# Two sorts of a graph kernel: part of each permutation's columns by indirect stores instead of one-hot products

## The chip, the cores and the metric

The kernel runs on one core of one Trainium2 chip. A core has five engines with instruction streams of their own: TensorE (PE in the profile; its weight loads are PEld), VectorE (DVE), ScalarE (ACT), GpSimd (POOL) and SyncE (SP), and sixteen DMA engines that move data between HBM and the on-chip memory SBUF. TensorE writes to PSUM. The engines wait for each other by semaphores. The metric is the device time of one execution in microseconds (us); lower is better.

## The reference

Four graph layers run one after the other on 6250 nodes of 128 features, over the same list of 100,000 edges (`src`, `dst`). What every layer needs is a sum over edges into their target node; this is the third layer's:

```
h = features * rsqrt(deg_out)[:, None]
agg = segment_sum(h[src], dst, num_segments=n)
agg = agg * rsqrt(deg_in)[:, None]
out = relu(agg @ weight + bias)
```

The edges come as two lists of integers. `dst` happens to be sorted, and the kernel does not use it: it sorts the edges itself, on the chip.

## The kernel before

The program is a chain of stages, and each ends with a barrier of all engines (`end_phase`): two sorts of the edges, lists for adjacency tiles, the first layer's node products, an edge pass (`diff`), node work, two edge passes with attention (`att0`, `att1`), and three dense products with the stored adjacency tiles. The change touches the sorts, the first 1478 us.

**What a sort does.** Nodes are in 49 tiles of 128. The edges lie as 128 partitions x 784 columns (EC = 784; sort 1) or, behind the first sort, 128 x 832 (STEPS = 832; sort 0). A sort puts the edges into 832 steps of 128, so that a step holds edges of one tile. Sort 1 runs first, sort 0 takes its result. For each sort `o` VectorE runs, in this order:

- `payload(o)`: packs an edge into one integer `CODE`, and its low ten bits and the rest into the float tiles `PAYA` and `PAYB`;
- `rank(o)`: with TensorE, gives each edge its place in the sorted order: 49 compares and 49 predicated copies. Its last lines split the place into a partition (the low seven bits, `LOWI`, as float `PPR`) and a step (`HIGHI`, as float `SPR`), and then signal `slots`;
- `build_columns(o)`: for each column of 128 edges the one-hot of its steps, `OHS` (128 x 832, half precision, line 1473), and twice the one-hot of its partitions times the payload, `OHP` (128 x 128, line 1475). Of the odd columns ScalarE makes the second `OHP` (`lift_columns`). TensorE multiplies them (`permute`, line 733, four matmuls of 416 columns a column) and adds all columns up in PSUM (`SUMS`): each place of the 128 x 832 result gets one edge's payload, unused places stay 0. The one-hots are in a ring of eight columns; a turn of the three loops is one ring, in two halves, with the semaphores `built`, `lifted` and `permuted`;
- `merge(o)`: waits for the last `permuted`, joins both halves of the payload out of PSUM into the integers `RANKI` and takes `IDX[o]` and `LO[o]` from them.

All of this is one chain: `payload(0)` needs what `merge(1)` made. GpSimd makes constants at the very start (lines 615 to 631) and then stands at the barrier until both sorts are done; SyncE loads the edges (lines 498, 500) and the first attention layer's weights (`load_l1(0)`), and stands there too. GpSimd's indirect DMA is used later, in the edge passes (line 666): each instruction gathers 128 table rows by a list of 128 places.

Of the kernel before, what the change touches and what calls it, by code (L numbers as in the profile page):

```python
# [15 lines left out]
I32 = mybir.dt.int32  # L16
ALU = mybir.AluOpType
# [3 lines left out]
P = 128  # L21
N, E, D = 6250, 100000, 128
HEADS, HD, FF, DZ = 8, 16, 512, 64
NT = -(-N // P)
# [8 lines left out]
TWIN = 64  # L33
# [4 lines left out]
GTURNS = STEPS // PB // 4  # L38
COLS = [STEPS, EC]
RING = 8  # L40
HALF = RING // 2
assert all(c % RING == 0 for c in COLS) and NT <= TWIN
VALID = 1 << 20
# [31 lines left out]
def wait(eng, s, what, value, slot=None):  # L75

    if isinstance(value, int) and value <= 0:
        return
    eng.wait_ge(s[what] if slot is None else s[what][slot], value + s.base[what])
# [25 lines left out]
def build(nc, a, out, debug=None):  # L105
    with ExitStack() as ctx:
# [8 lines left out]
        tab_kv = nc.dram_tensor("tab_kv", (NT * P, 2 * D), F32, kind="Internal").ap()  # L115
        tab_x = nc.dram_tensor("tab_x", (NT * P, D), F32, kind="Internal").ap()
        adj_all = nc.dram_tensor("adj", ((NW + 2) * P, NT * W4), F32, kind="Internal").ap()
        adj = adj_all.rearrange("(g p) (j w) -> g p j w", p=P, w=W4)
# [69 lines left out]

        Xf = X[:, :, :].rearrange("p t d -> p (t d)")
        LOK, DREL, KEEP = (Xf[:, i * SLOTS:(i + 1) * SLOTS] for i in range(3))  # L190
        at = 3 * SLOTS
# [71 lines left out]
        def end_phase(eng, key):  # L263

            n = phase[key] = phase.get(key, 0) + 1
            eng.drain().then_inc(phase_done, 1)
            eng.wait_ge(phase_done, ENGINES * n)
# [30 lines left out]
        def heads(ap):  # L298
# [10 lines left out]
            built="one_hots_built", permuted="columns_permuted", apart="distances_ready",  # L309
            lifted="one_hots_lifted").items()}  # L310
        sort_step = [sem(f"sort_step{o}") for o in range(2)]
        sort = [Events(sort_sems), Events(sort_sems)]
        sort[1].base = dict.fromkeys(sort_sems, 0)
        sort[0].base = {k: 1 if k in ("startp", "startt", "based", "ge", "tiles", "slots") else
                        2 * COLS[1] // RING if k in ("built", "permuted") else
                        COLS[1] // 2 if k in ("apart", "lifted") else NT for k in sort_sems}
        PASSES = ["diff", "att0", "att1"]
# [155 lines left out]
        def _(sp):  # L473
# [22 lines left out]
            for ids, dst in ((a["src"], SRCI), (a["dst"], DSTI)):  # L496
                for first, last in ((0, 112), (112, EFULL)):
                    sp.dma_start(dst[first:last, 0:EC], ids[first * EC:last * EC].rearrange("(p c) -> p c", c=EC))\
                        .then_inc(edges_in, 16)
                sp.dma_start(dst[EFULL:EFULL + 1, 0:EREST],  # L500
                             ids[EFULL * EC:E].rearrange("(p c) -> p c", c=EREST)).then_inc(edges_in, 16)
            load_l1(0)
            end_phase(sp, "sp")
            sp.wait_ge(x_pad, 1)
# [102 lines left out]
        def _(pool):  # L607
            n = [0]

            def step(ins):  # L610
                n[0] += 1
                ins.then_inc(const_step, 1)
                pool.wait_ge(const_step, n[0])
# [4 lines left out]
            nc.gpsimd.memset(EPS[:, :], 1e-5)  # L618
            nc.gpsimd.memset(MASK, 1.0)
            step(nc.gpsimd.memset(BEFORE, 1.0))  # L620
            step(nc.gpsimd.iota(IOTA[:, :], [[1, P]], base=0, channel_multiplier=0,
# [9 lines left out]
            nc.gpsimd.affine_select(out=MASK, in_=MASK, compare_op=ALU.is_gt, fill=0.0,  # L631
                                    base=N, pattern=[[-P, NT]], channel_multiplier=-1).then_inc(const_ready, 1)
            end_phase(pool, "pool")
            nc.gpsimd.iota(IOTAK, [[1, ITEMS]], base=0, channel_multiplier=0,
# [51 lines left out]
        def _(pe):  # L686
# [34 lines left out]
            def permute(o):  # L721

                s, n = sort[o], COLS[o] // RING
                w = STEPS // 2
# [384 lines left out]
        def _(act):  # L1109
# [21 lines left out]
            def lift_columns(o):  # L1131

                s, n = sort[o], COLS[o] // RING
                wait(act, s, "slots", 1)
# [226 lines left out]
        def _(dve):  # L1361
# [28 lines left out]
            def rank(o):  # L1390
# [60 lines left out]
                m.link(V.tensor_copy(SPR[:, 0:c], HIGHI[:, 0:c]))  # L1451
                dve.sem_inc(s["slots"])

            def payload(o, key, value):
# [10 lines left out]
            def build_columns(o):  # L1465

                s, n = sort[o], COLS[o] // RING

# [16 lines left out]
            def merge(o):  # L1485

                s, m = sort[o], chain[o]
                wait(dve, s, "permuted", 2 * (COLS[o] // RING))
                codes = RANKI.rearrange("p (k n) -> p k n", k=2)
                m.link(copied(RANK.rearrange("p (k n) -> p k n", k=2), halves(SUMS[:, 0:1024], STEPS)))  # L1490
                m.link(V.scalar_tensor_tensor(codes, halves(SUMS[:, 1024:2048], STEPS), float(1 << LOW),
                                              RANK.rearrange("p (k n) -> p k n", k=2), ALU.mult, ALU.add))
                V.tensor_single_scalar(IDX[o][:, :], RANKI, (1 << 13) - 1, ALU.bitwise_and)
                m.link(V.tensor_single_scalar(HIGHI, RANKI, 13, ALU.logical_shift_right))
                m.link(V.tensor_scalar(LO[o][:, :], HIGHI, float(-P), None, ALU.add))
# [515 lines left out]
```

## Time and profile before

| | us |
|---|---|
| median of three runs | 8468.13 (8445.93 to 8473.32) |
| profiled execution, whole | 8482.69 |
| its span, first to last instruction | 8481.0 |
| permutation of sort 1, `slots` to the end of `merge`'s second instruction | 605.5 |
| permutation of sort 0, the same | 653.55 |

The page's first part gives the busy time of each engine, the second the span in 40 slices of 212 us with the busy share in tenths. The sorts fill the first seven slices. A table of stretches then gives each engine's busy time between two moments, and the timeline the single instructions there. A VectorE instruction's time overlaps the next one's by some 0.08 us, so the spacing of the starts is the price, not the time of one.

### The profile page before, as it was taken

Reading aid. Unit: us, or ns where it says so; the run is one execution under the profiler, and the core shown is the slowest. Engines: PE = TensorE matmul, PEld = TensorE weight load, DVE = VectorE, ACT = ScalarE, POOL = GpSimd, SP = SyncE. Lnnn points to the kernel's source line nnn. Section 1 sums busy time; section 2 is a strip of 40 time slices with the busy share of each in tenths; the row PEclk is TensorE's granted clock in tenths of the full one; section 3 lists DMA queues with packets and bytes.
Section 4 is the critical chain, followed back from the end, with each engine's and each line's share of the span. In section 5 each row is a group of like instructions: output and inputs, shape, how many; then the busy total and the mean of one; then the engine's idle time right before and its main releaser. Section 6 shows DMA issues by size and latency. Waiting matters only on the chain. (4 is left out here: it accounts for less than half of the span.)

```text
span 8481.0 us, 132579 instructions
## 1 busy us (share of the span) xinstructions
PE 6196.2 (73%) x30617; PEld 4078.2 (48%) x30618; DVE 4867.1 (57%) x14510; ACT 3176.2 (37%) x6201; POOL 2488.8 (29%) x2518
## 2 busy tenths in 40 slices
PE   7997999567777764656666665565655579999998
PEld 3443444355555554444444454444444454444433
DVE  8999888666666656666666646666666540100000
ACT  2552555255555532444444442444444330000000
POOL 0000000266566510555555501555555400000000
PEclk9999999699888886777777786777777789999999
DMA  0000000244444431545555511444444517777799
GB/s 15 0 0 0 0 0 6 64 141 140 135 136 136 134 70 48 162 158 163 161 162 161 159 26 57 147 149 149 149 148 145 134 44 291 289 273 288 286 385 388
DMA packets 445521, 1166.23 MB, mean 138 GB/s; under 512 B 93566, under 2 KB 156606, under 8 KB 413148
## 3 DMA queue, kind: packets, MB, share of 16 engines
q1 hardware_dynamic: 336652, 891.04, 28.3%
q0 software_dynamic: 106496, 272.79, 12.9%
q8 instruction: 67, 1.10, 0.1%
q10 hardware_dynamic: 2256, 0.89, 0.0%
q14 instruction: 50, 0.41, 0.0%
HBM read 759.01 MB, written 404.15 MB: 137 GB/s over the span
## 5 line engine op out<-in xcount | busy, mean ns | idle before, releaser
L666 POOL DMA_INDIRECT ACC<-tab_kv,STAGE x1664 | 1626.1, 977 | 2085.0 <-DVE SCR L1732 729.9
L1187 ACT ACTIVATE PS<-PS,X 128x512 f32<-128x512 f32 x1456 | 967.1, 664 | 1308.8 <-remote 704.4
L872 PE MATMUL PS<-ITEM 128*128 128x512 f16 x1456 | 661.6, 454 | 819.8 <-ACT PS L1187 655.7
L733 PE MATMUL PS<-Q 128*128 128x416 f16 x6464 | 1174.9, 340 | 93.0 <-DVE Q L1475 93.0
L1679 DVE TENSOR_TENSOR ACC<-ACC,PS 128x137 f32 (+1 forms) x2288 | 749.6, 328 | 777.9 <-remote 354.1
L860 PE MATMUL PS<-SCR 128*128 128x137 f32 x3328 | 675.0, 361 | 584.2 <-DVE ACC L1679 477.6
L666 POOL DMA_INDIRECT SCR<-tab_h,STAGE x832 | 842.3, 1012 | 616.8 <-PE PS L864 304.2
L860 PEld LDWEIGHTS PS<-SCR 128*128 128x128 f32 x3328 | 568.6, 248 | 757.9 <-DVE ACC L1679 607.6
L733 PEld LDWEIGHTS PS<-Q 128*128 128x128 f16 x6464 | 611.6, 98 | 656.4 <-issue 197.6
L1028 PE MATMUL PS<-ACC,Q 128*128 128x512 f32 (+3 forms) x2548 | 843.7, 576 | 56.2 <-DMA ACC<-adj 56.0
L842 PE MATMUL PS<-Q,SCR 128*128 x4992 | 819.7, 316 | 86.4 <-issue 75.9
L842 PEld LDWEIGHTS PS<-Q,SCR 128*128 128x128 f32 x4992 | 755.9, 225 | 228.6 <-issue 206.3
L1473 DVE TENSOR_SCALAR Q<-Y,ACC 128x832 f16<-128x832 f16 x1616 | 696.1, 431 | 124.2 <-PE PS L733 123.9
L1174 ACT ACTIVATE SCR<-PS 128x512 f32<-128x512 f32 x624 | 373.1, 598 | 967.0 <-PE PS L832 376.5
L1475 DVE TENSOR_SCALAR Q<-SCR,ACC 128x128 f16<-128x128 f16 x2424 | 677.4, 308 | 0.0
L872 PEld LDWEIGHTS PS<-ITEM 128*128 128x128 f16 x1456 | 156.4, 107 | 979.9 <-issue 490.7
L1028 PEld LDWEIGHTS PS<-ACC,Q 128*128 128x128 f32 (+1 forms) x2548 | 328.8, 165 | 511.7 <-issue 430.3
L1192 ACT ACTIVATE X<-PS 128x512 f32<-128x512 f32 x936 | 558.3, 596 | 5.4 <-DMA adj<-X 5.4
L1140 ACT ACTIVATE SCR<-SCR,ACC 128x128 f16<-128x128 f16 x808 | 318.1, 394 | 644.1 <-PE PS L733 432.0
L1687 DVE TENSOR_SCALAR ITEM<-IOTA,X 128x512 f16<-128x512 f16 x1456 | 544.2, 374 | 0.4 <-issue 0.4
L1028 PE MATMUL PS<-ACC,Y 128*128 128x512 f32 (+1 forms) x1274 | 525.9, 571 | 1.4 <-DMA ACC<-adj 1.1
L832 PE MATMUL PS<-IDENT,SCR 128*128 128x128 f32 x2496 | 476.9, 326 | 2.5 <-ACT SCR L1174 2.5
(291 smaller groups left out, 7776.9 us busy)
## 6 DMA issues: line engine op xcount, KB each, us to landing
ACC<-adj SPq DMA_DIRECT2D x252, 1792.0 KB, 6.8
adj<-X SPq DMA_DIRECT2D x936, 256.0 KB
adj<-ITEM SPq DMA_DIRECT2D x520, 256.0 KB
ACC<-tab_kv,STAGE POOLq DMA_INDIRECT x1664
SCR<-tab_h,STAGE POOLq DMA_INDIRECT x832
tab_kv<-SCR SPq DMA_DIRECT2D x14, 896.0 KB, 4.1
ACC<-adj SPq DMA_DIRECT2D x21, 448.0 KB, 3.7
tab_h<-SCR SPq DMA_DIRECT2D x7, 448.0 KB, 3.0
```

Source lines behind the costliest of these rows:

```text
L666: nc.gpsimd.indirect_dma_start(G[:, q, j, 0:w], None, table, bass.IndirectOffsetOnAxis(STAGE[:, u, q * S4 + j:q * S4 + j + 1], 0))\
L733: ins = nc.tensor.matmul(SUMS[:, at:at + w], OHP[:, u, k, :], OHS[:, u, q * w:(q + 1) * w], start=first and u == 0, stop=last and u == RIN ...
L842: ins = nc.tensor.matmul(R[1][:, (u % 2) * 512 + j * P:(u % 2) * 512 + (j + 1) * P], OHT[:, u % 2, j, :], Qf[:, bass.ds(tiles[j] * D, D)], ...
L860: ins = nc.tensor.matmul(dst, oh, M[:, u % 2, j, :], start=True, stop=True)
L872: nc.tensor.matmul(CLASS_SUM[k % 2], OHS1[:, k % ring, :], OHD[:, k % ring, :], start=False, stop=True, skip_group_check=True).then_inc(ad ...
L1028: ins = nc.tensor.matmul(banks[g % 2][half:half + w, 0:width(g)], rows[:, t, :], TILES3[m % 3][:, j, 0:width(g)], start=t < halves, stop=t ...
L1187: nc.scalar.activation(CLASS_SUM[(k + 1) % 2], CLASS_SUM[k % 2], ACT.Copy, scale=KEEP[:, bass.ds(i, 1)])\
L1192: nc.scalar.activation(STG[k % ring], CLASS_SUM[k % 2], ACT.Copy).then_inc(ad["out"], 1)
L1473: V.tensor_scalar(OHS[:, u, :], IOTAS16[:, 0:STEPS], SPR[:, at], None, ALU.is_equal)
L1475: ins = V.tensor_scalar(OHP[:, u, k, :], IOTA16, PPR[:, at], pay[:, at], ALU.is_equal, ALU.mult)
L1679: V.tensor_tensor(dst, dst, SUMS[:, at:at + w], ALU.add).then_inc(s["acc"], 1)
L1687: V.tensor_scalar(OHD[:, k % ring, :], IOTA512[:, :], DREL[:, bass.ds(i, 1)], None, ALU.is_equal)\
```

## The change

Of sort 1's 784 columns the first 480 go through one-hot products as before (60 turns of the ring instead of 98), of sort 0's 832 the first 512 (64 turns instead of 104). For the other 304 and 320, VectorE computes `PLACE`, the index partition x 832 + step (or, for the padding without a place, an index behind the result), and GpSimd stores `CODE`, one column of 128 integers per instruction, to these places in a table in HBM, `placed[o]`. The tables are cleared by SyncE at the start. When all stores of a sort have landed, SyncE loads the table's first half as a 128 x 832 tile, `PLACED`, and `merge` adds it to what the products gave. The tiles `PLACE`, `PLACED` and `APPENDIX` lie in `X`, which is unused then.

```
+PROD_COLS = [512, 480]
...
+        placed = [nc.dram_tensor(f"placed{o}", (2 * P * STEPS, 1), I32, kind="Internal").ap() for o in range(2)]
...
+        PLACE, PLACED, APPENDIX = (Xf[:, i * STEPS:(i + 1) * STEPS] for i in range(3))
+        PLACE, PLACED = PLACE.bitcast(I32), PLACED.bitcast(I32)
...
+            rows = [table[0:P * STEPS, :].rearrange("(p c) one -> p (c one)", c=STEPS) for table in placed]
+            sp.wait_ge(placed_zero, 1)
+            for o in range(2):
+                sp.dma_start(rows[o], PLACED).then_inc(places_cleared, 16)
             load_l1(0)
+            for o in (1, 0):
+                wait(sp, sort[o], "scattered", 16 * (COLS[o] - PROD_COLS[o]))
+                if o == 0:
+                    wait(sp, sort[0], "slots", 1)
+                sp.dma_start(PLACED, rows[o]).then_inc(sort[o]["back"], 16)
             end_phase(sp, "sp")
...
             nc.gpsimd.memset(MASK, 1.0)
+            nc.gpsimd.memset(PLACED, 0).then_inc(placed_zero, 1)
+            nc.gpsimd.iota(APPENDIX, [[1, STEPS]], base=P * STEPS, channel_multiplier=STEPS,
+                           allow_small_or_imprecise_dtypes=True)
...
+            def scatter(o):
+
+                s = sort[o]
+                wait(pool, s, "places", 1)
+                for c in range(PROD_COLS[o], COLS[o]):
+                    nc.gpsimd.indirect_dma_start(placed[o], bass.IndirectOffsetOnAxis(PLACE[:, c:c + 1], 0),
+                                                 CODE[:, c:c + 1], None).then_inc(s["scattered"], 16)
+
+            pool.wait_ge(places_cleared, 32)
+            for o in (1, 0):
+                scatter(o)
             end_phase(pool, "pool")
...
-                s, n = sort[o], COLS[o] // RING
+                s, n = sort[o], PROD_COLS[o] // RING
...
                 dve.sem_inc(s["slots"])
+                first = PROD_COLS[o]
+                m.link(V.scalar_tensor_tensor(PLACE[:, first:c], LOWI[:, first:c], float(STEPS), HIGHI[:, first:c],
+                                              ALU.mult, ALU.add))
+                V.tensor_tensor(PLACE[:, first:c], PLACE[:, first:c], APPENDIX[:, first:c], ALU.min).then_inc(s["places"], 1)
...
-                wait(dve, s, "permuted", 2 * (COLS[o] // RING))
+                wait(dve, s, "permuted", 2 * (PROD_COLS[o] // RING))
                 codes = RANKI.rearrange("p (k n) -> p k n", k=2)
...
+                wait(dve, s, "back", 16)
+                m.link(V.tensor_tensor(RANKI, RANKI, PLACED, ALU.add))
```

The line of `s, n` changes so in `permute`, `lift_columns` and `build_columns` alike.

GpSimd's stream at the end of its constants, before (`SCR` and `IOTA` are the tiles of the constants, `ACC` the first tile behind the barrier):

```order
L619 MEMSET NODE 128x49
L620 MEMSET SCR 128x128
L621 ISA
L621 IOTA IOTA 128x128 [waits const_step]
L623 IOTA SCR 128x832 [waits const_step]
...
L631 AFFINE_SELECT NODE<-NODE 128x49 [waits const_step]
L634 IOTA ACC 128x1420 [waits phase_done]
```

and now (`X` holds the new tiles; `ACC` in the stores is `CODE`):

```order
L636 MEMSET NODE 128x49
L637 MEMSET X 128x832
L638 ISA
L638 IOTA X 128x832
L640 MEMSET SCR 128x128
L641 IOTA IOTA 128x128 [waits const_step]
L643 IOTA SCR 128x832 [waits const_step]
...
L651 AFFINE_SELECT NODE<-NODE 128x49 [waits const_step]
L659 DMA placed<-ACC,X 212992x1 [waits places_ready,places_cleared]
L659 DMA placed<-ACC,X 212992x1 x303
L659 DMA placed<-ACC,X 212992x1 [waits places_ready]
```

Two instructions of 832 columns stand ahead of the constants, and 624 stores between them and the barrier. SyncE's stream between the edge loads and the barrier, now:

```order
L508 DMA ACC<-in_dst 1x432
L513 DMA placed<-X 128x832 [waits placed_zero]
L513 DMA placed<-X 128x832
L484 DMA WL<-in_Wpos 128x128
...
L492 DMA B1T<-in_b1t 128x4
L519 DMA X<-placed 128x832 [waits codes_scattered]
L519 DMA X<-placed 128x832 [waits slots_ready,codes_scattered]
L497 DMA Q<-in_x 128x48x128 [waits x_pad,phase_done]
```

The two clearing stores stand behind the edge loads and ahead of the weights, the two read backs behind all loads; before, line 500's load was followed by the weights and these by the barrier. VectorE's stream at the end of sort 1's loop, before:

```order
L1481 COMPARE_AND_BRANCH
L1366 TENSOR_SCALAR ACC<-PS 128x832 [waits columns_permuted]
L1491 SCALAR_TENSOR_TENSOR ACC<-PS,ACC 128x832 [waits sort_step1]
L1493 TENSOR_SCALAR IDX<-ACC 128x832 [waits sort_step1]
```

and now:

```order
L1517 COMPARE_AND_BRANCH
L1398 TENSOR_SCALAR ACC<-PS 128x832 [waits columns_permuted]
L1527 SCALAR_TENSOR_TENSOR ACC<-PS,ACC 128x832 [waits sort_step1]
L1530 ISA ACC<-ACC,X 128x1664 [waits codes_back,sort_step1]
```

The add of `PLACED` stands, with the wait for the read back, between the sum's two instructions and the first use of the result.

## Rows read from the trace of the kernel before

**Rows 1.** Page, parts 1 and 2: busy time by engine; 40 slices, tenths.

```profile
span 8481.0 us, 132579 instructions
PE 6196.2 (73%) x30617; PEld 4078.2 (48%) x30618; DVE 4867.1 (57%) x14510; ACT 3176.2 (37%) x6201; POOL 2488.8 (29%) x2518
...
POOL 0000000266566510555555501555555400000000
```

**Rows 2.** Stretches: start:end, length, busy by engine (count), TensorE clock, DMA share, GB/s.

```profile
108.70:714.20 605.50, 570.12 (x3136) 294.06 (x3136) 550.84 (x1963) 329.29 (x784) 0.00 (x0) 0.99 0.00 0
822.20:1475.75 653.55, 604.82 (x3328) 317.50 (x3328) 577.70 (x2083) 349.36 (x832) 0.00 (x0) 0.99 0.00 0
```

**Rows 3.** Groups by line, sort 1's stretch: busy us, mean ns, idle before, releaser.

```profile
L733 PE MATMUL PS<-Q 128*128 128x416 f16 x3136 | 570.1, 340 | 40.3 <-DVE Q L1475 40.3
L1473 DVE TENSOR_SCALAR Q<-Y,ACC 128x832 f16<-128x832 f16 x784 | 337.8, 431 | 51.6 <-PE PS L733 51.4
L1475 DVE TENSOR_SCALAR Q<-SCR,ACC 128x128 f16<-128x128 f16 x1176 | 328.4, 308 | 0.0
```

**Rows 4.** Timeline, VectorE, one turn of each sort: start us, us, instruction, [idle before].

```profile
400.63 0.44 DVE L1473 TENSOR_SCALAR Q<-Y,ACC 128x832 f16<-128x832 f16 x1
...
403.95 0.44 DVE L1473 TENSOR_SCALAR Q<-Y,ACC 128x832 f16<-128x832 f16 x1 [0.51 <-PE PS L733]
...
406.74 0.44 DVE L1473 TENSOR_SCALAR Q<-Y,ACC 128x832 f16<-128x832 f16 x1
...
1455.21 0.43 DVE L1473 TENSOR_SCALAR Q<-Y,ACC 128x832 f16<-128x832 f16 x1
...
1458.70 0.44 DVE L1473 TENSOR_SCALAR Q<-Y,ACC 128x832 f16<-128x832 f16 x1 [0.68 <-PE PS L733]
...
1461.42 0.43 DVE L1473 TENSOR_SCALAR Q<-Y,ACC 128x832 f16<-128x832 f16 x1
```

**Rows 5.** Timeline, the end of sort 1's permutation, the start of ranking.

```profile
712.07 1.02 DVE L1366 TENSOR_SCALAR ACC<-PS 128x832 f32<-128x832 f32 x1 [3.11 <-PE PS L733]
...
724.83 10.46 PE L695 MATMUL PS<-Y,SCR 128*128 128x416 f16 x44 [12.80 <-DVE Y L1396]
```

**Rows 6.** Timeline, GpSimd's gathers in the edge pass `diff`.

```profile
1618.93 0.95 POOL L666 DMA_INDIRECT SCR<-tab_h,STAGE  x1 [0.30 <-issue]
1620.19 0.95 POOL L666 DMA_INDIRECT SCR<-tab_h,STAGE  x1 [0.30 <-issue]
...
1652.10 1.18 POOL L666 DMA_INDIRECT SCR<-tab_h,STAGE  x1 [9.47 <-PE PS L864]
...
2166.97 1.06 POOL L666 DMA_INDIRECT SCR<-tab_h,STAGE  x1 [0.30 <-issue]
2168.34 0.94 POOL L666 DMA_INDIRECT SCR<-tab_h,STAGE  x1 [0.30 <-issue]
```

**Rows 7.** Timeline, VectorE's compares beside gathers, edge pass `diff`.

```profile
1944.10 0.34 DVE L1687 TENSOR_SCALAR ITEM<-IOTA,X 128x512 f16<-128x512 f16 x1
...
2040.61 0.95 POOL L666 DMA_INDIRECT SCR<-tab_h,STAGE  x1 [0.30 <-issue]
...
2040.93 0.25 DVE L1686 TENSOR_SCALAR ITEM<-IOTA,X 128x128 f16<-128x128 f16 x1
2041.09 0.58 DVE L1687 TENSOR_SCALAR ITEM<-IOTA,X 128x512 f16<-128x512 f16 x1
```

**Rows 8.** DMA issues: out<-in, queue, count, size, median us to landing.

```profile
tab_h<-SCR SPq DMA_DIRECT2D x7, 448.0 KB, 3.0
...
ITEM<-in_x SPq DMA_DIRECT2D x3, 448.0 KB, 4.0
```

**Rows 9.** Timeline, the first 11 us: GpSimd's constant, VectorE's wait for the edges.

```profile
1.94 0.82 POOL L623 IOTA SCR<- 128x832 f32 x1
...
9.26 0.57 DVE L1457 TENSOR_SCALAR ACC<-ACC 128x784 int32<-128x784 int32 x1 [4.16 <-DMA ACC<-in_dst]
9.86 0.98 DVE L1458 SCALAR_TENSOR_TENSOR ACC<-ACC 128x784 int32<-128x784 int32 x1
```

More of the change, by code:

```diff
@@ L39 @@
 COLS = [STEPS, EC]
+PROD_COLS = [512, 480]
 RING = 8
 HALF = RING // 2
-assert all(c % RING == 0 for c in COLS) and NT <= TWIN
+assert all(c % RING == 0 and k % RING == 0 for c, k in zip(COLS, PROD_COLS)) and NT <= TWIN
 VALID = 1 << 20
@@ L309, in build @@
             built="one_hots_built", permuted="columns_permuted", apart="distances_ready",
-            lifted="one_hots_lifted").items()}
+            lifted="one_hots_lifted", places="places_ready", scattered="codes_scattered",
+            back="codes_back").items()}
+        places_cleared, placed_zero = sem("places_cleared"), sem("placed_zero")
         sort_step = [sem(f"sort_step{o}") for o in range(2)]
@@ L313, in build @@
         sort[1].base = dict.fromkeys(sort_sems, 0)
-        sort[0].base = {k: 1 if k in ("startp", "startt", "based", "ge", "tiles", "slots") else
-                        2 * COLS[1] // RING if k in ("built", "permuted") else
-                        COLS[1] // 2 if k in ("apart", "lifted") else NT for k in sort_sems}
+        sort[0].base = {k: 1 if k in ("startp", "startt", "based", "ge", "tiles", "slots", "places") else
+                        2 * PROD_COLS[1] // RING if k in ("built", "permuted") else
+                        PROD_COLS[1] // 2 if k in ("apart", "lifted") else
+                        16 * (COLS[1] - PROD_COLS[1]) if k == "scattered" else 16 if k == "back" else
+                        NT for k in sort_sems}
         PASSES = ["diff", "att0", "att1"]
@@ L1131, in lift_columns @@
             def lift_columns(o):
-                s, n = sort[o], COLS[o] // RING
+                s, n = sort[o], PROD_COLS[o] // RING
                 wait(act, s, "slots", 1)
@@ L1465, in build_columns @@
             def build_columns(o):
-                s, n = sort[o], COLS[o] // RING
+                s, n = sort[o], PROD_COLS[o] // RING
                 def column(it, u, first):
```

## The prediction

> **What bounds the kernel now.** I read the page's busy table and slices first. No engine is busy throughout [rows 1]: the limits differ by stage, so the change has to be priced in its own stage. GpSimd does nothing in the first seven of the 40 slices [rows 1]. The sorts lie there. The table of stretches then isolates the two permutations: from the moment a sort's places are ready (`slots`) to the first instruction of its `merge` that needs the whole sum, 605.5 us for sort 1 and 653.55 us for sort 0, 1259.05 us together, at full TensorE clock, with GpSimd at 0.00 and DMA at 0.00 [rows 2]. Before and behind them stand chained stages, and nothing else of the program runs beside them, so a microsecond saved in either stretch is one saved at the end.
>
> Inside a stretch, the groups by line show TensorE busy 570 us of 605.5 and VectorE with its two lines 338 + 328 us; VectorE waits 51 us for TensorE, TensorE 40 us for VectorE [rows 3]. They pace each other: one turn of eight columns takes 406.74 - 400.63 = 6.11 us in sort 1 and 1461.42 - 1455.21 = 6.21 us in sort 0; VectorE pauses 0.51 and 0.68 us in it and works without a gap otherwise [rows 4]. 98 turns x 6.11 = 598.8, and the stretch up to VectorE's first merge instruction at 712.07 lasts 603.4 [rows 2, 5]: 4.6 us are filling and draining. The two merge instructions behind it take the other 2.1 us. Sort 0: 104 x 6.21 = 645.8 of 653.55 - 2.1 = 651.4, 5.6 us over. So the stretch is columns times a price, and fewer columns shorten it in proportion.
>
> **The change, part by part.** *What goes.* 304 of 784 columns (38 turns) and 320 of 832 (40 turns) are no longer built or multiplied. With 60 turns the loop of sort 1 is 60 x 6.11 + 4.6 = 371.2 us, with 64 turns that of sort 0 is 64 x 6.21 + 5.6 = 403.0 us. Alone, this would free 232.2 + 248.4 = 480.6 us.
>
> *What comes instead, on GpSimd.* 304 and 320 indirect stores of 128 codes each, in the same stretches. The trace has no indirect store; the nearest rows are the gathers, also one list of 128 places per instruction. Back to back they start 1620.19 - 1618.93 = 1.26 us apart, 0.95 of it the instruction and 0.30 idle (1.25 in most rows; gathers of 512 B and 1 KB rows have the same median, so size does not set it) [rows 6]. That is the lower end. The upper end is the 1.18 us that a gather takes after a wait, 1.18 + 0.30 = 1.48 [rows 6]. I take 1.37 us: 2168.34 - 2166.97, a gather of 1.06 us whose whole life lay under half-precision VectorE instructions [rows 6]. Sort loops are such instructions without a pause, so that row is nearest. It gives 304 x 1.37 = 416.5 us and 320 x 1.37 = 438.4 us.
>
> *The ends of that path.* Two VectorE instructions make PLACE before the stores can start; one of that kind over 784 columns takes 0.98 us [rows 9], over 304 about 0.4, so 0.8 for both (2.0 at most). Behind the last store stand its landing and the read back of PLACED (416 KB) by SyncE: a store of 448 KB lands 3.0 us after its issue, a load of 448 KB 4.0 us [rows 8], 7.0 together; then the new add in `merge`, 1.0 us by the merge's other full-width instruction [rows 5]. The two older merge instructions run ahead of the wait and are covered. GpSimd's path is 0.8 + 416.5 + 7.0 + 1.0 = 425.3 us in sort 1 and 0.8 + 438.4 + 7.0 + 1.0 = 447.2 us in sort 0.
>
> *VectorE's path beside it.* Rows show that GpSimd can hold a VectorE instruction up: the 128x512 half-precision compare took 0.34 us at 1944.10, and 0.58 us at 2041.09, where it began 0.48 us into a gather [rows 7]. If each store cost the loop these 0.24 us, less the pauses of 0.51 and 0.68 us per turn that take up part of it, sort 1 needs 371.2 + 304 x 0.24 - 60 x 0.51 = 413.6 and sort 0 403.0 + 320 x 0.24 - 64 x 0.68 = 436.3 us; with 0.8 for PLACE, the two merge instructions (2.1) and the add, 417.5 and 440.2. Below GpSimd's path in both; without any hold-up 375.1 and 406.9. GpSimd ends last, and TensorE and VectorE will sit idle for some 10 to 50 us before each merge.
>
> *The sum.* 605.5 - 425.3 = 180.2 and 653.55 - 447.2 = 206.4, together 386.6 us. The profiled execution took 8482.7 us (span 8481.0): it becomes 8096. The median of the three runs is 8468.1, 14.6 lower; I take the same gain off it: **8082 us**. At 1.25 us per store, and no hold-up, the gain is 216.7 + 244.8 = 461.5 (8007); at 1.48 us it is 146.8 + 171.2 = 318 (8150).
>
> *Edits that I cost at nothing.* GpSimd's MEMSET and IOTA of 128x832 delay its constants by about 1.6 us (an IOTA of this width took 0.82 us), but VectorE waits 4.16 us for the edge lists anyway [rows 9]; with that cover gone it is 1.6 us. SyncE's two clearing stores stand in its queue behind the edge loads and ahead of the layer's weights, which nothing needs before the sorts end; should they slow the last edge load, it is 3 us at most (one store's landing). On SyncE only the phase end stands behind the two new waits, on GpSimd the phase end behind the stores; on VectorE everything stands behind the wait for `back`, which is why it is in the sum. That TensorE idles longer before sort 0's ranking is nothing new: its first rank matmul follows a gap of 12.80 us already [rows 5].
>
> *A rule against this change.* The rows above show hold-ups of 0.1 us on the gather and 0.24 us on VectorE [rows 6, 7]. The Trainium skill, page "SBUF — State Buffer", section "SBUF: two separate sides", says that GpSimd cannot write a DMA's descriptors while VectorE runs an instruction in a two-port mode, and the page gives 620 ns alone against 3100 ns overlapped. By its figure, as an estimate, a store would start every 3.4 us during the loops and the time would be near 8500. The rows here show the direction and not the size; the mechanism is the third rival.
>
> **The rivals.**
> *1. The stores are limited by the DMA engines, not by GpSimd.* No row shows 4-byte writes to scattered HBM addresses; for it speaks that every store has 128 of them, against it that the engines are idle in these stretches [rows 2]. The gain is gone when a store takes (605.5 - 8.8) / 304 = 1.96 us in sort 1 and 2.01 in sort 0. In the middle, at 1.7 us: 525.6 and 552.8 us, gain 180.7, **8287 us**. The Trainium skill, "DMA: Bandwidth & Descriptors", section "Specifications", has transfers under 512 B done as read-modify-write; no run here shows what that costs.
>
> *2. GpSimd is undisturbed*, at 1.25 us a store or a little less: **8007 us**, or 7991 where its path falls under VectorE's own (605.5 - 375.1 and 653.55 - 406.9, gain 477).
>
> *3. VectorE keeps GpSimd out (slower).* If a store only gets through in a pause of VectorE's loop, one per turn, 60 go out during sort 1's loop and 244 after it at 1.25: 0.8 + 371.2 + 305 + 8.0 = 685.0 us, 79.5 more than now; sort 0: 0.8 + 403.0 + 256 x 1.25 + 8.0 = 731.8, 78.3 more. The time is **8626 us**. It decides from about 3.0 us per store within the loop on: there 371.2 / 3.0 = 124 stores are hidden and the 180 left take 225 us, which brings back 605.5. For it: VectorE's instructions follow each other with no gap between pauses. Against it: the compare of 2041.09 stood right behind that of 2040.93, and still it was the one that was stretched, while the gather at 2040.61 took its usual 0.95 us [rows 7]. The page named above describes this mechanism; here it is priced by rows alone.
>
> *4. It does not do what it says:* the columns shrink but the two paths end where they end now, 8468; it needs a store of 2.0 us exactly and is only the seam between 1 and 3.
>
> **How the numbers follow.** Forecast (1.25 to 1.48 us a store) 0.68; rival 1 (1.48 to 1.95) 0.15; rival 2 below the forecast's end 0.03; rival 3, or DMA engines so slow that a store takes over 2.0 us, 0.12; rival 4 0.02. The forecast's own range is 8007 to 8150. For 8 in 10 it goes down to 7985 (rival 2) and up to 8260, a store of 1.66 us, which takes in nearly half of rival 1. Within 0.3% (25 us, about what a measurement of this kernel can tell from no change) lies only rival 4: faster 0.86, same 0.02, slower 0.12.
>
> **What would show it.** In the changed kernel's table of stretches the two permutations should last about 425 and 447 us, with GpSimd's indirect stores 1.37 us apart, VectorE's turn a little above 6.11 us, and VectorE's longest wait in `merge`, for the read back, 10 to 50 us. A spacing of 1.25 makes it rival 2; instructions of 0.95 us with gaps well over 0.30, or a landing long after the last store, point to rival 1; stores of several us each inside the loop and 1.25 behind it are rival 3. Wrong at the root would be a stretch that keeps its length though its columns are gone, or time lost behind the sorts.

## The result, and the profile after

The changed kernel takes 8790.9 us (median of eight runs, 8783.8 to 8796.4) against 8475.6 us for the kernel before on the same chip: ratio 1.0376, 95% interval 1.0359 to 1.0394. The forecast was 8082. The change costs 315 us instead of bringing 387.

The page of the changed kernel (the tenths are shares of 40 slices, as in [rows 1]):

```profile
span 8772.7 us, 122531 instructions
...
PE 5776.5 (66%) x28121; PEld 3839.9 (44%) x28122; DVE 4445.7 (51%) x12956; ACT 2911.3 (33%) x5577; POOL 3102.8 (35%) x3144
...
PE   4159415957777775566666665555556569999998
...
DVE  5059504966666665666666655666666651110000
...
POOL 3720372026666660155555520455555500000000
PEclk7579757978989897787777777777777779999999
```

GpSimd now works in slices 1 to 7, as forecast, and exactly there TensorE and VectorE all but stop: each sort shows a 1 beside GpSimd's 7 and a 9 behind it. Behind the sorts nothing is lost up to the first gather of the edge pass, which starts 309 us later (1926.3 against 1617.2). The table of stretches cuts each permutation at the last store:

```profile
core 0: us, PE busy (x) PEld busy (x) DVE busy (x) ACT busy (x) POOL busy (x), PEclk, DMA share, GB/s
108.50:512.00 403.50, 61.69 (x208) 26.45 (x208) 37.72 (x132) 21.73 (x52) 300.48 (x304) 0.56 0.02 1
512.00:868.00 356.00, 313.47 (x1712) 160.12 (x1712) 301.38 (x1072) 179.75 (x428) 0.00 (x0) 0.96 0.00 1
977.80:1403.00 425.20, 60.99 (x208) 26.15 (x208) 37.89 (x132) 21.73 (x52) 314.29 (x320) 0.56 0.02 1
1403.00:1782.00 379.00, 337.96 (x1840) 172.53 (x1840) 323.88 (x1152) 193.26 (x460) 0.00 (x0) 0.96 0.00 1
```

While 304 stores went out, the loop did 208 matmuls, which is 13 half turns of four columns; in the kernel before, the same 403 us hold 2087. The other 107 half turns came afterwards, and the first of them not at once. The last store ends at 511.17, and VectorE's next half turn still waits until 535.97:

```profile
500.99 0.44 DVE L1509 TENSOR_SCALAR Q<-Y,ACC 128x832 f16<-128x832 f16 x1 [42.01 <-remote]
535.97 0.44 DVE L1509 TENSOR_SCALAR Q<-Y,ACC 128x832 f16<-128x832 f16 x1 [32.16 <-remote]
543.37 0.44 DVE L1509 TENSOR_SCALAR Q<-Y,ACC 128x832 f16<-128x832 f16 x1 [1.88 <-PE PS L765]
```

From 543 on a turn takes 6.09 us, the old pace. Counted up to the end of the new add in `merge` (869.7 and 1783.8), the permutations take 761.2 and 806.0 us; they took 605.5 and 653.55 [rows 2]. That is 308 us more, nearly the whole loss of 315.

The stores themselves came out as forecast, in rows that answer to [rows 6] (start, length, and in brackets the idle time ahead):

```profile
1109.83 0.95 POOL L659 DMA_INDIRECT placed<-ACC,X  x1 [0.30 <-issue]
1111.09 0.96 POOL L659 DMA_INDIRECT placed<-ACC,X  x1 [0.30 <-issue]
1112.36 0.96 POOL L659 DMA_INDIRECT placed<-ACC,X  x1 [0.30 <-issue]
```

They start 1.26 us apart, 1.32 in the mean; SyncE begins to read back at 512.37, 1.2 us behind the last store. But VectorE, whose pauses were 0.51 us [rows 4], soon waits some 42 us before each half turn:

```profile
1069.98 0.59 DVE L1509 TENSOR_SCALAR Q<-Y,ACC 128x832 f16<-128x832 f16 x1 [39.91 <-remote]
1114.83 0.46 DVE L1509 TENSOR_SCALAR Q<-Y,ACC 128x832 f16<-128x832 f16 x1 [41.85 <-remote]
1159.61 0.62 DVE L1509 TENSOR_SCALAR Q<-Y,ACC 128x832 f16<-128x832 f16 x1 [41.94 <-remote]
```

In sort 1 the hold builds up: beside the first stores the half turns come 6 us apart, then one 20 us and one 42 us behind the one ahead, and from then on they come 44.80 us apart. And the groups by line of 108.5 to 512 (busy, mean, then idle time and what ended it) point in a circle:

```profile
L765 PE MATMUL PS<-Q 128*128 128x416 f16 x208 | 61.7, 478 | 345.5 <-DVE Q L1511 265.1 <-issue 80.3
...
L1509 DVE TENSOR_SCALAR Q<-Y,ACC 128x832 f16<-128x832 f16 x52 | 22.7, 436 | 357.5 <-remote 350.4 <-PE PS L765 3.8 <-issue 3.3
```

TensorE seems to wait for VectorE, and VectorE for something "remote". The trace's record of semaphore changes gives the direction: VectorE's and ScalarE's signals come at once, and what both wait for is `permuted`, which changes some 37 us after the half turn's last matmul ends in the trace (drawn end 1122.79, change 1159.46). So either TensorE's signals are held up, or TensorE is much slower than its drawn rows. The page warns that ends of matmuls are modelled.

### The profile page after: what moved, and what is told of

The parts are those of the page before. It is cut to its first block and busy times, and to the rows that moved or that the text cites. A ratio compares the mean times of both kernels' runs of the same rounds, so it can differ in the third digit from the quotient of the medians.

```text
span 8772.7 us, 122531 instructions
## 1 busy us (share of the span) xinstructions
PE 5776.5 (66%) x28121; PEld 3839.9 (44%) x28122; DVE 4445.7 (51%) x12956; ACT 2911.3 (33%) x5577; POOL 3102.8 (35%) x3144
## 5 line engine op out<-in xcount | busy, mean ns | idle before, releaser
L765 PE MATMUL PS<-Q 128*128 128x416 f16 x3968 | 774.1, 355 | 799.9 <-DVE Q L1511 601.5
L765 PEld LDWEIGHTS PS<-Q 128*128 128x128 f16 x3968 | 385.2, 102 | 1188.8 <-issue 861.0
L659 POOL DMA_INDIRECT placed<-ACC,X x624 | 614.8, 985 | 781.3 <-DVE X L1488 573.0
L1509 DVE TENSOR_SCALAR Q<-Y,ACC 128x832 f16<-128x832 f16 x992 | 428.4, 432 | 856.3 <-remote 743.1
L1172 ACT ACTIVATE SCR<-SCR,ACC 128x128 f16<-128x128 f16 x496 | 195.3, 394 | 1264.8 <-remote 759.6
L1060 PEld LDWEIGHTS PS<-ACC,Q 128*128 128x128 f32 (+1 forms) x2548 | 327.9, 164 | 513.3 <-issue 432.5
```

The lines of the kernel that those rows point to most:

```text
L659: nc.gpsimd.indirect_dma_start(placed[o], bass.IndirectOffsetOnAxis(PLACE[:, c:c + 1], 0), CODE[:, c:c + 1], None).then_inc(s["scattered"] ...
L765: ins = nc.tensor.matmul(SUMS[:, at:at + w], OHP[:, u, k, :], OHS[:, u, q * w:(q + 1) * w], start=first and u == 0, stop=last and u == RIN ...
L1060: ins = nc.tensor.matmul(banks[g % 2][half:half + w, 0:width(g)], rows[:, t, :], TILES3[m % 3][:, j, 0:width(g)], start=t < halves, stop=t ...
```

## The experiments

Kernels that were run together share one chip, and each is compared with the kernel before on that chip (8545.4 us beside the first four below, 8515.3 beside the next four, 8550.9 beside the next three, 8556.6 beside the last three). The first eleven have one time each, and times of the kernel before on one chip lay up to 51 us apart (8445.9 to 8497.0), so differences of that size say nothing by themselves; the last three kernels have a median of four times and an interval. In the edits, `(store)` stands for the indirect store of the changed kernel.

**Is it the one semaphore, or the stores' density?** The edits stand in GpSimd's `scatter`.

```
c_four_sems   CODE[:, c:c + 1], None).then_inc(s[f"scattered{c % 4}"], 16)
a_spread      (store)  + step(nc.gpsimd.memset(SPARE_COLS, 0.0))        # 128x128
d_turns     + if i % 5 == 0 and i // 5 < turns: wait(pool, s, "built", 2 * (i // 5))
              (store)
b_gathers     PROD_COLS = COLS                                           # full loops
              nc.gpsimd.indirect_dma_start(GOT[:, c:c + 1], None, placed[o], ...)
```

> The changed kernel, with the stores signalling four semaphores in turn and not one. Theory S (10,000 increments of one semaphore that nobody takes up are in the way): each semaphore has a quarter of them, the half turns' waits of 42 us shrink or go, and the time falls towards the forecast of 8082 us. Theories Q, E and W: 8790 us, half turns 44.8 us apart, as in the changed kernel.

> Every indirect store is followed by a fill of a 128x128 tile on GpSimd (and the wait for it), so that the stores come about 1.6 us apart and not 1.26. Theory Q (what is in the way is a backlog: the chip works off a store in 1.40 us, GpSimd issues one every 1.26 us, and TensorE's signals stand in that queue): below one store per 1.40 us no backlog forms, the column loops run at their own pace beside the stores, the two stretches take 304 x 1.6 + 9 = 495 us and 320 x 1.6 + 9 = 521 us, and the kernel about 8230 us. Theory E (each store by itself holds TensorE's signals, however far apart): the half turns stay some 40 us apart while stores run, the stretches grow with the longer run of stores to about 850 and 890 us, and the kernel takes about 8960 us.

> The changed kernel, with the stores dealt out to the turns of the loop: GpSimd waits until VectorE has built the one-hots of a turn (8 columns) and then issues 5 stores, so that no more than 5 follow each other unasked. Theory Q: a burst of 5 builds a backlog of 5 x (1.40 - 1.26) = 0.7 us that drains within the turn; a turn takes the larger of 5 x 1.40 = 7.0 us and the loop's 6.2 us, the stretches about 61 x 7.0 = 427 us and 64 x 7.0 = 448 us, and the kernel about 8090 us. Theory E (each store holds TensorE's signals by itself): a turn stays far above 7 us (two waits of some 10 us or more in each) and the kernel above 8500 us.

> The full column loops of the kernel before, and beside them as many indirect gathers of 4 bytes from HBM into SBUF as the changed kernel has stores, back to back; what they bring is used nowhere. Theory W (the writes of 4 bytes to HBM are in the way): the loops run undisturbed, both stretches stay at 605 and 654 us, the kernel takes 8476 us. Theory Q (any back-to-back indirect transfers): some 10 half turns are all that goes on while 304 and 320 gathers run, each stretch grows by about 370 us, and the kernel takes about 9200 us.

*Measured.* c_four_sems 8873.3 us, 328 slower than before, 13 half turns beside each run of stores: theory S falls. b_gathers 9321.3, 776 slower, with TensorE's row of the first store run as empty as in the changed kernel:

```profile
110.50:509.00 398.50, 56.96 (x192) 24.16 (x192) 32.87 (x117) 18.07 (x43) 297.65 (x304) 0.56 0.02 1
```

So it is not the 4-byte writes: gathers that nobody uses do it too, and theory W falls. a_spread is 182 us faster than before (8363.1): its fill of 0.20 us makes the stores start 1.46 us apart in most rows, 1.54 in the mean, and a half turn beside them takes 4.1 us (sort 1) and 4.9 us (sort 0), not 44.8. d_turns is 96 us faster (8449.3); signals of sort 1 still came up to 10 us late, because its bursts run together where GpSimd is behind the loop: twelve stores on end from 311.06 to 325.09 stand ahead of that signal. Density matters greatly, as theory Q had it, but neither gain reaches Q's figure, and in a_spread signals came up to 7 us late although no two stores start less than 1.46 us apart.

One half of Q's picture does show in the traces. The hold ends 1.40 us times the number of stores behind the start of the first: 110.43 + 304 x 1.40 = 536.0 in the changed kernel, where VectorE's long waits end at 535.97. It is so beside all twelve runs of stores or gathers in the six kernels that issue them 0.30 us apart (after, c_four_sems, b_gathers, and f_half_lists, h_probe and j_split below), within 3.1 us, and the wait of 10 us in d_turns ends at 328.39, against 311.06 + 12 x 1.40 = 327.9. So something is worked off at 1.40 us for each indirect instruction and falls behind when they come faster. It is not the transfers themselves, for SyncE's read back, which waits until all stores have landed, begins at 512.37.

**What is counted, and is TensorE late or its signal?** Half the places in each list; plain transfers of the same 4-byte words; a signal on each column's last matmul; and wider gaps.

```
f_half_lists  b_gathers with GOT[0:64, c:c + 1] and PLACE[0:64, c:c + 1]
g_plain       b_gathers with nc.gpsimd.dma_start(GOT[:, c:c + 1], at[:, c:c + 1], ...)
h_probe       ins.then_inc(s["permuted"] if u % HALF == HALF - 1 else probe, 1)
i_fewer       PROD_COLS = [592, 560];  (store) + step(nc.gpsimd.memset(SPARE_COLS, 0.0))   # 128x704
```

> As b_gathers (full column loops, gathers beside them that are used nowhere), but each gather has 64 places and not 128; their number and their signals stay. b_gathers took 776 us more than the kernel before. Theory Qd (what is backed up is counted in places of a list: 1.40 us for 128 of them): 64 take 0.70 us, less than the 1.25 us between two gathers, no backlog forms, TensorE's signals are prompt, and the kernel takes within 60 us of the kernel before. Theory Qi (it is counted in instructions or in their 16 signals): the half turns again come some 44 us apart and the kernel takes about 780 us more than the kernel before.

> As b_gathers, but each gather is a plain transfer of one column of 128 words of 4 bytes, issued by GpSimd back to back, with its addresses known at build time. Theory I (it takes an indirect list, worked out by GpSimd, to be in TensorE's way): the loops run at their own pace, the kernel takes about the time of the kernel before. Theory A (any transfers of 128 words of 4 bytes issued back to back by GpSimd do it): the half turns come tens of us apart while they run, and the kernel takes some hundreds of us more than the kernel before.

> The changed kernel, with a signal on each column's last matmul: the first three of a half turn go to a semaphore on which nobody waits. Theory Q (signals of TensorE stand in a queue and leave it together): the four signals of a half turn come at the same instant, some 37 us after the matmuls, the half turns stay 44.8 us apart, and the time is as the changed kernel's, 300 us above the kernel before. Theory O (each signal of TensorE is let through by itself, one in 44.8 us): a half turn takes 179 us, only 2 or 3 are done while stores run, and the kernel is about 60 us slower than the changed kernel. Theory M (the matmuls really end late and the trace draws their ends too early): the first three signals are spread over the wait, as the matmuls would be.

> The changed kernel with fewer stores, further apart: 224 and 240 columns go through stores (560 and 592 through products), and a fill of 704 columns on GpSimd, some 0.7 us, stands behind each store. Theory Q: at some 1.95 us a store no backlog forms, stores take 224 x 1.95 + 9 = 446 and 240 x 1.95 + 9 = 477 us, the loops 70 x 6.19 = 433 and 74 x 6.3 = 466 us, and the kernel is 159 + 177 = 336 us faster than the kernel before. Theory E (each store holds TensorE's signals by itself for some us): of the half turns that share a stretch with 1.6 stores each, each gets 2 to 4 us longer, the stretches become 600 to 700 us, and the kernel is no faster than before.

*Measured.* f_half_lists 9324.7, 809 slower: 64 places hold the loop as 128 do. g_plain 8528.1, 13 us from the kernel before; 304 plain transfers went out 0.58 us apart, twice as densely as the stores, and in those 177 us the loop ran on:

```profile
110.50:287.50 177.00, 164.66 (x901) 84.89 (x902) 161.14 (x572) 94.91 (x228) 170.89 (x303) 0.98 0.04 1
```

The same stretch of b_gathers has 112 matmuls. So it is neither 4-byte traffic nor GpSimd being busy; it takes the indirect instruction.

h_probe (8847.6, 332 slower) settles what is late. Its record of semaphore changes for one half turn, beside the ends that the trace draws:

```
column   drawn end of its last matmul   its signal changes   after the one before
1        1109.57                        1117.47
2        1110.96                        1127.30               9.83
3        1112.34                        1138.50              11.20
4        1113.25                        1149.70              11.20
```

The signals are spread over the wait, as theory M said: TensorE really works that slowly, and the drawn ends are wrong here; the other half of Q, signals that stand in a queue, falls. A column is four matmuls and four weight loads, eight instructions; 11.20 / 8 = 1.40 us, and 32 instructions in 44.80 us are 1.40 each, if a load costs what a matmul does: they always come in pairs here, so only the 2.80 us of a pair are measured.

i_fewer (8423.9, 91 faster) was to give TensorE room, and did: not one signal of sort 1 came late. But something else grew (groups by line, 111 to 572 us):

```profile
L1513 DVE TENSOR_SCALAR Q<-SCR,ACC 128x128 f16<-128x128 f16 x670 | 382.1, 747 | 0.0
L1511 DVE TENSOR_SCALAR Q<-Y,ACC 128x832 f16<-128x832 f16 x448 | 345.1, 770 | 2.1 <-PE PS L767 2.1
...
L662 POOL MEMSET X<- 128x704 f32 x223 | 181.7, 815 | 0.2
```

VectorE's instructions took 747 and 770 ns where they had 308 and 431 [rows 3]: the fills that I put in as spacers hold VectorE, and it became the bound at 4.1 us for a half turn (112 of them in the 461 us). The experiment answered its question and spoilt its own gain.

**Counted in instructions? And gaps without fills.**

```
j_split       for b in range(0, w, w // 2): matmul of w // 2 columns (32 + 32 instructions for a half turn)
k_landed      PROD_COLS = [592, 560];  (store) + wait(pool, s, "scattered", 16 * (c - PROD_COLS[o] + 1))
l_pause       PROD_COLS = [544, 512];  (store) + 4 x (pool.sem_inc(pace); pool.wait_ge(pace, ...))
```

> The changed kernel with each matmul of the loop cut in two of 208 columns, each with its own load of the weights: per half turn 32 matmuls and 32 loads and not 16 and 16, over as many columns. Theory M (while stores follow each other closely, TensorE gets through one instruction, load or matmul, in 1.40 us: 32 x 1.40 = 44.8 us): a half turn beside stores takes 64 x 1.40 = 89.6 us, some 5 of them fit beside the stores of each sort. Theory N (what is slow is counted in columns of the moving tile, or is one wait for each half turn): the half turns stay 44.8 us apart.

> 224 and 240 columns through stores (560 and 592 through products); GpSimd waits until a store has landed before it issues the next, so that it stands idle for about 1 us between two and fills nothing. Theory M with a gap (TensorE is held only while indirect stores follow within some 0.3 us): the half turns keep 3.1 us, VectorE's instructions keep 431 and 308 ns, stores come some 2.0 us apart, the stretches take 224 x 2.0 + 9 = 457 and 240 x 2.0 + 9 = 489 us, and the kernel is 605 - 457 + 654 - 489 = 313 us faster than the kernel before. Theory E (every store holds TensorE, however far apart): half turns of 4 us and more, under 150 us gained.

> 272 and 288 columns through stores (512 and 544 through products), and behind each store four rounds of GpSimd signalling a semaphore to itself and waiting for it, which touch no tile. The stores come some 1.7 us apart (estimate). Theory M with a gap: if 0.7 us between two stores is enough for TensorE, the half turns keep 3.1 us, the stretches take 272 x 1.7 + 9 = 471 and 288 x 1.7 + 9 = 499 us, the kernel is 134 + 155 = 289 us faster than before; if it is not, some half turns are held for several us each, as in a_spread (gap about 0.5 us), and it gains under 200 us.

*Measured.* j_split, 321 us slower than before (8872.2), has twice the instructions over the same columns, and VectorE's waits double:

```profile
1050.21 0.44 DVE L1512 TENSOR_SCALAR Q<-Y,ACC 128x832 f16<-128x832 f16 x1 [41.63 <-issue]
1139.27 0.43 DVE L1512 TENSOR_SCALAR Q<-Y,ACC 128x832 f16<-128x832 f16 x1 [86.25 <-remote]
1228.28 0.58 DVE L1512 TENSOR_SCALAR Q<-Y,ACC 128x832 f16<-128x832 f16 x1 [86.20 <-remote]
1318.72 0.44 DVE L1512 TENSOR_SCALAR Q<-Y,ACC 128x832 f16<-128x832 f16 x1 [87.45 <-remote]
```

(1318.72 - 1050.21) / 3 = 89.5 us, 1.40 for each of 64 instructions. Theory M holds: beside indirect instructions 0.3 us apart, TensorE gets through one instruction in 1.40 us (a load and a matmul in 2.80), whether the matmul is long or short. That is one for each indirect instruction that is worked off.

k_landed is 123 us faster (8427.8). With 1.43 us of idle time ahead of each store, no signal of the loop was more than 0.02 us late, at full clock (110.5 to 539 us):

```profile
110.50:539.00 428.50, 403.34 (x2219) 209.31 (x2220) 390.35 (x1393) 232.94 (x555) 177.82 (x174) 1.00 0.01 0
```

A half turn took 3.08 us. Here, at last, loop and stores overlap as the prediction had it; I missed the size because the stores came 2.45 us apart, not 2.0, and GpSimd's 224 x 2.45 = 549 us outlasted the loop. l_pause, 49 us slower (8600.1), missed altogether: its four signals and waits did not space the stores, which stayed 1.27 us apart in most rows (1.49 in the mean, with a longer gap now and then), and half turns beside them took 7.2 us.

**How wide a gap, filled or idle, and how much is to be had.**

```
n_ticks       PROD_COLS = [560, 528];  wait(pool, s, "ticks", c - PROD_COLS[o] + 1) + (store)
              VectorE:  elif u % 2 == 0: ins.then_inc(s["ticks"], 1)
o_landed      k_landed with PROD_COLS = [632, 600]
p_fill        PROD_COLS = [560, 528];  (store) + step(nc.gpsimd.memset(SPARE_COLS, 0.0))   # 128x320
```

> 256 and 272 columns through stores (528 and 560 through products); VectorE signals at every second column of its one-hots, and GpSimd waits for one such signal before each store, so that stores come about 1.55 us apart (a gap of some 0.6 us, no fill) and stop by themselves when the loop stops. Theory M with a gap, and 0.6 us enough: the half turns keep 3.1 us, the stretches take 66 x 6.19 + 6 = 415 and 70 x 6.3 + 8 = 449 us, and the kernel is 605 - 415 + 654 - 449 = 395 us faster than the kernel before. If 0.6 us is not enough, TensorE is held now and then, as in a_spread, and with it the ticks; the stretches are 480 us and more and the gain is under 290 us.

> As k_landed (each store waits for the landing of the one ahead of it, 2.45 us apart there, and no half turn was held), with the work dealt out so that both sides end together: 184 and 200 columns through stores, 600 and 632 through products. Theory M with a gap: stores take 184 x 2.45 + 9 = 460 and 200 x 2.46 + 9 = 501 us, the loops 75 x 6.19 = 464 and 79 x 6.3 = 498 us, each plus some 4 us behind it, and the kernel is 605 - 468 + 654 - 505 = 286 us faster than the kernel before (ratio about 0.966). Were each store in TensorE's way for some us by itself, k_landed's 123 us would not grow.

> As n_ticks in its columns (256 and 272 through stores), but with a fill of 320 columns behind each store instead of the ticks: a gap of some 0.65 us and a store in 1.6 us. Theory M with a gap: TensorE is held little or not at all; VectorE pays for the fills (i_fewer's of 0.70 us took it about 0.8 us for each half turn, two fills; a_spread's of 0.20 us next to nothing), some 0.2 us for each; the stretches take 256 x 1.6 + 9 = 419 to 440 us and 272 x 1.6 + 9 = 444 to 470 us, the gain is 350 to 390 us. If gaps of 0.65 us are not enough, under 290 us.

*Measured.* All three beat both kernels: n_ticks 8223.5 us, ratio to the kernel before 0.9615 (0.9584 to 0.9646); o_landed 8274.1, 0.9672 (0.9643 to 0.9702); p_fill 8273.7, 0.9662 (0.9636 to 0.9687). o_landed has the 286 us of its expectation (8556.6 - 8274.1 = 282): with both sides balanced, stores and loop overlap fully. p_fill gained 283 us, not 350 to 390, and its expectation puts under 290 down to gaps that are too short; the trace says otherwise. Its loop was not held by the stores (no signal of sort 1 came more than 0.02 us late) but by its fills, VectorE busy in 462.56 of 465.10 us:

```profile
110.90:576.00 465.10, 391.59 (x2094) 194.71 (x2095) 462.56 (x1316) 219.91 (x524) 382.92 (x512) 0.99 0.02 1
```

n_ticks gained 333 us, not 395: ticks pile up while GpSimd is behind, and it then issues up to five stores on end, beside which TensorE's signals come up to 3.4 us late:

```profile
314.74 0.96 POOL L660 DMA_INDIRECT placed<-ACC,X  x1 [2.48 <-DVE Q L1512]
316.10 0.98 POOL L660 DMA_INDIRECT placed<-ACC,X  x1 [0.40 <-DVE Q L1512]
317.46 0.98 POOL L660 DMA_INDIRECT placed<-ACC,X  x1 [0.38 <-issue]
318.82 0.98 POOL L660 DMA_INDIRECT placed<-ACC,X  x1 [0.38 <-DVE Q L1512]
322.19 0.96 POOL L660 DMA_INDIRECT placed<-ACC,X  x1 [2.38 <-DVE Q L1512]
```

The kernels in one table, sort 1, half turns beside stores (by VectorE's rows between the first store and the last; the 44.8 and 89.5 are the spacing once the hold has built up):

| kernel | time from the end of a store to the next | a half turn, us | what holds it |
|---|---|---|---|
| before | no stores | 3.06 | TensorE and VectorE pace each other |
| after, c_four_sems, h_probe | 0.30 | 44.8 | TensorE, 1.40 us an instruction |
| j_split | 0.30 | 89.5 | the same, twice the instructions |
| l_pause | mostly 0.30, now and then longer | 7.2 | TensorE, most of the time |
| d_turns | 0.30, up to 13 stores on end, then longer | 4.5 | TensorE, up to 10 us |
| a_spread | 0.50 (0.20 of it filled) | 4.1 | TensorE, now and then |
| n_ticks | 0.40 in groups, then 1 to 2.4 | 3.37 | TensorE, up to 3.4 us |
| p_fill | 0.78 (0.51 filled) | 3.54 | VectorE, by the fills |
| i_fewer | 0.98 to 1.2 (0.70 to 0.8 filled) | 4.1 | VectorE, by the fills |
| k_landed, o_landed | 1.43 | 3.08, 3.11 | nothing |

Between 0.50 and 0.78 us of gap, which is 1.46 and 1.76 us from start to start, the hold on TensorE disappears. That fits something that is worked off in 1.40 us, but for a_spread, which is held at 1.46; whether the gap counts or the time from start to start, these kernels don't tell. What inside the chip couples an indirect instruction to TensorE stays open: the runs show that it is not the transfers (g_plain), not their direction (b_gathers), not the number of places (f_half_lists), not the signals (c_four_sems), and that it is counted in TensorE's instructions.

## Why the prediction was wrong

**The step that failed** is the one called "VectorE's path beside it". It took the loop beside stores as 371.2 us plus a hold-up of 0.24 us per store on VectorE, and looked for the hold-up on VectorE and GpSimd alone. TensorE was left out; that it could be slowed by GpSimd's instructions was no term and no rival. The path without hold-up was 375.1 and 406.9 us; it measured 761.2 and 806.0. The 386 and 399 us between are the time for which TensorE was held: in sort 1 it did 13 half turns in the 428 us up to 536, which take 40 us undisturbed. Together they are 785 us, and the two paths had been 477 us shorter than the stretches before: 308 us are lost.

**Terms that held.** *Columns times a price:* a turn took 6.09 us behind the stores and 6.16 in k_landed beside them, forecast 6.11 and 6.21. *Stores 1.37 us apart, bounds 1.25 to 1.48:* 1.32 in the mean. *GpSimd's path:* the read backs began at 512.37 and 1402.7, 16 and 17 us ahead of the sum (108.5 + 0.8 + 416.5 + 3.0 = 528.8, and 1420.0). *VectorE's hold-up:* in k_landed its two instructions have means of 434 and 312 ns against 431 and 308 [rows 3]; over 496 and 743 of them and 154 stores that is 0.03 us per store, not 0.24. [rows 7] showed one stretched compare, which was no measure. (The first paragraph lets the 605.5 us end at `merge`'s first instruction; they reach to the end of its second, as the sums have it.)

**The rivals.** Rival 1 (slow 4-byte stores) did not come: DMA share 0.02, and gathers do the same harm. Rival 2 was right on GpSimd, which was undisturbed, and fell with the loop. Rival 3 ended nearest (8626, slower), with the wrong victim: it had GpSimd kept out by VectorE, so that stores wait for the loop; here the loop waits for the stores. The share of "slower", 0.12, hung on GpSimd or the DMA engines and had the sign right for a reason that did not occur.

**The signs that it named.** "A stretch that keeps its length though its columns are gone" was named as wrong at the root, and is what came. The spacing of stores alone would have read as a success.

**What the trace before could have told.** The hold is in it. GpSimd waits after every four gathers in most of the edge passes, but each pass begins with 20 on end, and the lower price of a gather was read from one of these runs (1617.19 to 1642.63, [rows 6]). Beside that run two matmuls of TensorE are drawn to their ends at 1627.78 and 1628.21, and ScalarE, which waits for their signals, starts at 1634.48 and 1644.31:

```profile
1627.40 0.38 PE L872 MATMUL PS<-ITEM 128*128 128x512 f16 x1
...
1634.48 0.66 ACT L1187 ACTIVATE PS<-PS,X 128x512 f32<-128x512 f32 x1 [7.99 <-remote]
...
1644.31 0.60 ACT L1174 ACTIVATE SCR<-PS 128x512 f32<-128x512 f32 x1 [8.65 <-remote]
```

Those signals come at 1634.46 and 1644.29, 6.7 and 16 us behind the drawn ends; at 1623.3, and again at 1647.1, they come at once, and 1617.19 + 20 x 1.40 is 1645.2. I took the price of the new work from those rows and let its effect on the neighbours be that of the two engines I had looked at. "No row shows it" was written for the stores' cost; for TensorE a row did show it, as a wait marked "remote".

The profile before gave 0.24 us for the hold-up between VectorE and GpSimd. The Trainium skill, "SBUF — State Buffer", section "SBUF: two separate sides", says that VectorE's two-port instructions and GpSimd's share a port pair as an exclusive lock. The fills here agree with that lock (308 to 747 ns beside fills of 0.8 us), the indirect stores hardly touch it (0.03 us). The 3.4 us a store that the prediction worked out as the rule against the change did not come: in n_ticks, beside a loop at 3.37 us a half turn, stores went out 1.36 us apart in their groups and kept 0.97 us each. The same section of the Trainium skill says, of the ports of SBUF, that TensorE and ScalarE never wait on anyone. g_plain agrees; in the changed kernel TensorE takes 1.40 us an instruction. Whether that is a wait at a port no run shows, so the sentence is not refuted, but it must not be read as saying that nothing on GpSimd can hold TensorE up.

## What to carry to other kernels

Work that is moved to an idle engine is free only if its instructions leave the others alone, so ask of each new instruction what every running engine does beside it, TensorE too, and put a bound on that where no row shows it. Look first for a stretch where such instructions already run on end, and for waits marked "remote" on the engines behind it. A long run of indirect DMA instructions beside a matmul loop needs gaps: waiting for each one's landing, with the work dealt out anew, turned 3.8% slower into 3.3% faster, and ticks from the loop made it 3.85%. Where two engines each seem to wait for the other, look at when the semaphore changes and not at where the matmul's row ends, and put signals on matmuls inside the loop: they show TensorE's real pace.

## What the runs showed of the hardware

- With indirect DMA instructions (stores or gathers, 64 or 128 places) 0.30 us apart, TensorE got through one load and one matmul in 2.80 us, 1.40 for an instruction: 44.80 us for 32, 89.5 us for 64. With 0.78 us and more between them it was not held; plain transfers 0.58 us apart did not hold it. The granted clock averages 0.56 there, near the lower of its two levels (1.2 GHz), with TensorE held for some 40 us before each half turn; that level does not explain the hold, since the rows drawn at it make 61.69 / 13 = 4.7 us of a half turn, against 570.12 / 196 = 2.9 us before [rows 2], and not 44.8.
- The hold outlasts the stores: it ends 1.40 us times their number behind the start of the first (536.0 by that sum, 535.97 measured, the last store's end at 511.17), although all stores have landed by 512.37.
- The trace draws matmuls at the pace of the granted clock while TensorE is held (208 of them in 61.69 us), and books the rest as TensorE waiting for VectorE. Semaphore changes, 37 us after the drawn end, and "remote" waits of the engines behind it are the signs.
- A fill on GpSimd beside half-precision compares on VectorE stretches them: 0.51 us of fill twice per half turn made it 3.54 us, 0.70 to 0.8 us twice 4.1, against 3.08. As a spacer a fill is not free, an idle wait is.
- Four signals of GpSimd to itself behind each store, with a wait for each, did not space the stores (l_pause: still 1.27 us apart in most rows); a wait for the store's landing did (2.45 us).
